# A graph token loop with frames cut as 64 and 11 nodes, the 11s in shared 32-row tiles

## The chip, the cores and the metric

The kernel runs on one core of a Trainium2 chip. The metric is the device time of one execution in microseconds (us). Engines in the profile: PE is TensorE (PEld its weight loads), DVE is VectorE, ACT is ScalarE, POOL is GpSimd, SP is SyncE, which here only issues DMAs.

## What is computed

A graph network turns 64 x 64 frames of 75 nodes with 3 features into one token of 64 numbers per frame; the tokens then pass, with 32 text rows per batch, through one attention layer and 30 steps of a feed-forward map. The change is in the first part:

```
x = einsum('btvc,co->btvo', x, W); x = einsum('uv,btvo->btuo', A, x)
x = (x + b - m) * (g * rsqrt(v + EPS)) + be        # relu after layers 0 and 1
# three such layers, widths 3 -> 128 -> 128 -> 64, then
h = x.mean(axis=2)                                  # over the 75 nodes
```

A mixes the 75 nodes of a frame and is the same for all frames and layers.

## The kernel before, in words

`setup` (from line 154) folds the constants and mixes the 3 input features with A (line 478, fp32), for 4 quarters of 5 frames x 205 groups; each product is copied out of PSUM by ScalarE (`z_whole`, line 284), split into an fp16 high and low part (lines 297 and 430) and stored to HBM (line 248) in the order in which the loop will read it. It also builds a band matrix: 20 DMAs (`band_half`, line 230) put pieces of A beside each other, so that 64 consecutive rows of a run of 375 nodes can be mixed by one matmul although frames end within them; lines 310 and 453 split it into fp16 AThi and ATlo.

`tokenise` (from line 499) is the loop: 205 groups, each of 4 units, a unit being 5 frames = 375 nodes; the units are worked on as two pairs. The five engines have their own lists of steps (`body`), written by hand and kept in order by semaphores; two groups make one turn of a hardware loop, and `par` picks one of two buffers. SyncE fetches z of the group after next (two DMAs, line 147). For one group:

- TensorE. `layer0` (line 582), called once per pair: six matmuls with 64-row tiles, two at a time, make y0 in banks 0 and 1 (384 columns each). `mix` (line 600), once per pair: a pair of units is cut into six chunks of 64 rows; a chunk touches one or two frames, 75 or 150 columns; each is three matmuls (high x high, high x low, low x high) for each unit of the pair, side by side on 64-row tiles; the result z1 lies in banks 2 to 5. `layer1`: of the first pair three fp16 matmuls per unit from the split z1 (lines 614 to 616, "split" in the prediction, in banks 5 and 4); of the second pair one fp32 matmul per unit, for the group before (line 622, "late", in banks 6 and 7; a fp32 matmul shows as two rows). The order in a body is: layer 0 of the next group, first call; both mixes; layer 0, second call; late of the group before; split of this one.
- ScalarE. y0 high parts and the whole of one half (lines 648 to 650, three instructions per call); z1 high parts and wholes (lines 655, 657, 660: five).
- VectorE. y0 low part of one half (line 715, twice), z1 low part of one unit (720), four weighings (727: bias, relu and the mean of A's columns as weights, out of PSUM), two node sums (734).
- GpSimd. y0 low part of the other half (678, twice), z1 low part of the other unit (683), two additions that halve the node sums (692).

The second mix waits for a weighing (`y1_done[1]`), as z1 and the split product share banks 4 and 5:

```
if p == 1 and late(it, 1):
    pe.wait_ge(y1_done[1], unit(it - 1, 0) + 1)
...
Z1B = 2; Y1B = ((5, 4), (6, 7))
```

`fuse` (line 764) does the rest: tokens from the node sums (line 868), attention, the feed-forward steps.

## Time and profile before

| what | us |
|---|---|
| median of 3 runs (1547.33 to 1549.05) | 1547.43 |
| span of the profiled execution | 1548.8 |
| token loop, first layer 0 to last node sum | 64.5 to 1090.2 |
| PE busy / DVE / POOL / ACT over the span | 1488.9 / 1392.2 / 1332.9 / 1224.3 |

The profile is one execution: of it the page shows the span alone, which lies within the range of the runs and 1.4 us over their median. A timeline row gives start, duration, engine, line, operation, output and inputs with their shapes; "x2" merges rows that follow each other, and the duration is then from the first start to the last end. "64\*128" after a matmul's operands is its tile: 64 rows by 128 columns of the array. A matmul's recorded duration is longer than its streaming, as matmuls overlap, so starts are compared with starts. In brackets stands the idle time of the engine ahead of the row and what ended it.

### The profile page before, as it was taken

How to read it: one execution, taken by the hardware profiler on the slowest of the kernel's cores; microseconds unless marked ns; L12 is line 12 of the kernel's file. 1: busy time of each engine (PE TensorE's matmuls, PEld its weight loads, DVE VectorE, ACT ScalarE, POOL GpSimd, SP SyncE). 2: the span in 40 equal slices, each digit the busy share in tenths (PEclk: the TensorE clock that was granted, in tenths of full speed). 3: DMA queues.
4: the chain of work that ended last, by engine and by line, in shares of the span. 5: the costliest groups of instructions: out<-in, count | busy, mean ns of one | idle time of the engine just before them, and what ended most of it. 6: DMA issues, size and time to landing. Idle time of an engine off the chain costs nothing. (4 is left out here: it accounts for less than half of the span.)

```text
span 1548.8 us, 63953 instructions
## 1 busy us (share of the span) xinstructions
PE 1488.9 (96%) x22603; PEld 1157.1 (75%) x22603; DVE 1392.2 (90%) x3311; ACT 1224.3 (79%) x2912; POOL 1332.9 (86%) x1309
## 2 busy tenths in 40 slices
PE   7499999999999999999999999999895999999998
PEld 7477777777777777777777777777784888888887
DVE  6389999999999999999999999999878999999998
ACT  3388888888888888888888888888345777877776
POOL 2289999999999999999999999999677888888887
PEclk9999999999999999999999999999986999999999
DMA  5300000000000000000000000001020000000001
GB/s 118 101 9 8 8 7 7 7 8 8 8 8 7 7 8 8 8 8 7 7 8 8 8 8 7 7 7 26 9 54 22 0 0 0 0 0 0 0 0 41
DMA packets 21671, 21.68 MB, mean 14 GB/s; under 512 B 12254, under 2 KB 19342, under 8 KB 21271
## 3 DMA queue, kind: packets, MB, share of 16 engines
q1 hardware_dynamic: 19482, 19.28, 4.7%
q0 software_dynamic: 1120, 1.44, 0.4%
q10 hardware_dynamic: 1044, 0.64, 0.2%
q8 instruction: 14, 0.23, 0.1%
q14 instruction: 11, 0.09, 0.0%
HBM read 14.43 MB, written 6.92 MB: 14 GB/s over the span
## 5 line engine op out<-in xcount | busy, mean ns | idle before, releaser
L727 DVE SCALAR_TENSOR_TENSOR y<-ps,negb,abar 128x375 f32<-128x375 f32 x820 | 459.0, 601 | 20.9 <-PE ps L622 2.1
L600 PE MATMUL ps<-AThi,y0hi 64*128 64x150 f16 (+1 forms) x4920 | 446.0, 218 | 4.1 <-POOL y0lo L678 3.9
L600 PE MATMUL ps<-ATlo,y0hi 64*128 64x150 f16 (+1 forms) x4920 | 446.1, 214 | 0.0
L600 PE MATMUL ps<-AThi,y0lo 64*128 64x150 f16 (+1 forms) x4920 | 445.8, 215 | 0.0
L678 POOL TENSOR_TENSOR y0lo<-y_whole,y0hi 128x384 f16<-128x384 f32 x410 | 375.8, 917 | 43.1 <-issue 14.9
L692 POOL TENSOR_TENSOR y<-y 128x370 f32<-128x370 f32 x410 | 400.9, 978 | 0.9 <-DVE y L727 0.8
L1307 POOL TENSOR_TENSOR rs<-var,expo 128x8 f32<-128x8 f32 x180 | 313.5, 1753 | 54.1 <-DVE var L1374 54.1
L648 ACT ACTIVATE y0hi<-ps 128x384 f16<-128x384 f32 x410 | 217.8, 531 | 149.5 <-PE ps L582 145.0
L622 PE MATMUL ps<-z_whole,W1s 128*128 128x375 f32 x820 | 313.6, 504 | 0.0
L657 ACT ACTIVATE z_whole<-ps 128x375 f32<-128x375 f32 x615 | 293.2, 535 | 0.8 <-PE ps L600 0.7
L734 DVE TENSOR_REDUCE pooledT<-y 128x380 f32 (+1 forms) x410 | 223.1, 545 | 51.7 <-POOL y L692 51.4
L600 PEld LDWEIGHTS ps<-AThi,y0hi 64*128 64x128 f16 x4920 | 237.4, 94 | 10.5 <-POOL y0lo L678 4.2
L600 PEld LDWEIGHTS ps<-ATlo,y0hi 64*128 64x128 f16 x4920 | 243.1, 95 | 0.0
L715 DVE SCALAR_TENSOR_TENSOR y0lo<-ps,y0hi 128x384 f16<-128x384 f32 x410 | 225.6, 550 | 19.4 <-ACT y0hi L648 19.4
L600 PEld LDWEIGHTS ps<-AThi,y0lo 64*128 64x128 f16 x4920 | 239.4, 94 | 0.0
L650 ACT ACTIVATE y_whole<-ps 128x384 f32<-128x384 f32 x410 | 224.1, 547 | 0.0
L683 POOL TENSOR_TENSOR z1lo<-z_whole,z1hi 128x375 f16<-128x375 f32 x205 | 184.9, 902 | 44.7 <-ACT z1hi L660 44.7
L649 ACT ACTIVATE y0hi<-ps 128x384 f16<-128x384 f32 x410 | 218.9, 534 | 0.0
L1351 PEld LDWEIGHTS ps<-w,gT 128*128 128x128 f32 x1440 | 190.4, 193 | 6.9
L622 PEld LDWEIGHTS ps<-z_whole,W1s 128*128 128x128 f32 x820 | 139.1, 189 | 72.9
L1351 PE MATMUL ps<-w,gT 128*128 128x128 f32 x1440 | 190.9, 276 | 0.0
L1371 DVE BATCH_NORM_STATS2 bn_pairs<-g 128x6 f32<-128x128 f32 x720 | 158.1, 282 | 0.0
(190 smaller groups left out, 2476.4 us busy)
## 6 DMA issues: line engine op xcount, KB each, us to landing
z_static<-z_rows SPq DMA_DIRECT2D x410, 18.0 KB
xs<-in_x_v SPq DMA_DIRECT2D x5, 720.7 KB, 9.5
z_rows<-zp SPq DMA_DIRECT2D x10, 240.0 KB
h_rows<-h SPq DMA_DIRECT2D x16, 96.0 KB, 1.8
h2r<-h_rows SPq DMA_DIRECT2D x6, 256.0 KB, 2.6
out<-h2r SPq DMA_DIRECT2D x6, 256.0 KB, 2.3
z_rows<-zp POOLq DMA_DIRECT2D x5, 240.0 KB, 3.0
h<-in_txt SPq DMA_DIRECT2D x1, 512.0 KB, 4.7
```

Of the source, the lines that this page charges most:

```text
L600: last = nc.tensor.matmul(ps[:, Z1B + 2 * p + j, f0 * V:f0 * V + w], y[rows, par, p, t * C:(t + 1) * C], a[rows, BAND0[t]:BAND0[t] + w], s ...
L622: nc.tensor.matmul(ps[:, Y1B[1][i], 0:GV], W1s[:], z1f[:, par, 1 + i, :], start=True, stop=True).then_inc(y1_ready[i], 1)
L649: nc.scalar.activation(y0hi[:, par, p, 0:HC], ps[:, Y0B, 0:HC], ACT.Relu).then_inc(y0hi_done, 1)
L650: nc.scalar.activation(y0f[:, p, :], ps[:, Y0B, 0:HC], ACT.Relu).then_inc(y0f_done, 1)
L657: nc.scalar.activation(z1f[:, par, 2 * p + i - 1, :], ps[:, Z1B + 2 * p + i, 0:GV], ACT.Identity).then_inc(z1f_done, 1)
L678: nc.gpsimd.tensor_tensor(y0lo[:, par, p, 0:HC], y0f[:, p, :], y0hi[:, par, p, 0:HC], ALU.subtract).then_inc(y0lo_by_pool, 1)
L692: nc.gpsimd.tensor_tensor(y[:, :, U1:2 * U1], y[:, :, U1:2 * U1], y[:, :, 0:U1], ALU.add).then_inc(halved, 1)
L715: nc.vector.scalar_tensor_tensor(y0lo[:, par, p, HC:2 * HC], ps[:, Y0B + 1, 0:HC], 0.0, y0hi[:, par, p, HC:2 * HC], ALU.max, ALU.subtract) ...
L727: nc.vector.scalar_tensor_tensor(y1[:, par, 2 * p + i].rearrange("p f v -> p (f v)"), ps[:, Y1B[p][i], 0:GV], negb1[:, 0:1], abar[:].rearr ...
L734: nc.vector.tensor_reduce(pooledT[:, 2 * p:2 * p + 2, bass.ds(it * GF, GF)], y1[:, par, 2 * p:2 * p + 2, :, U1:V], AX_X, ALU.add).then_inc ...
L1307: nc.gpsimd.tensor_tensor(rs[:, b, :], var[:, b, :], expo[:], ALU.pow).then_inc(rs_done, 1)
L1351: last = nc.tensor.matmul(ps[:, cn, j * P:(j + 1) * P], gT[:, b, j * P:(j + 1) * P], wf, start=False, stop=(j == CP - 1), skip_group_check ...
```

## The change

Frames are no longer cut as a run of 375 rows. Each frame's first 64 nodes fill a 64-row tile of their own (75 columns of A), and the remaining 11 nodes of its frames go, for two frames and half of the middle one, into a 32-row tile (28 rows used, 4 cleared); four units stand in four such tiles side by side (`rest`, 225 columns for three frames). The stored z, the layout of y0 and the band matrix (525 columns for 750) follow, so that `z_whole` takes three instructions for one and the band 26 DMAs for 20. `mix` now works on all four units of a group: the 32-row sets, then frames 0 and 1, then 2 to 4, ahead of which it waits for the second call's y0. The call of layer 0 no longer stands for a pair of units but for a set of frames. All z1 keeps banks 2 to 5, and layer 1 has banks 6 and 7 for both of its halves. In the bodies: ScalarE evacuates two z1 units after the second y0 call, VectorE sums the nodes of four units at once, ahead of the z1 low part, and weighs the two late units together; GpSimd does one addition ahead of the first y0 low part, and the other at the end. The token matmuls read the node sums at shifted columns. Lines that only rename or reshape are left out, and in the bodies of the engines the removed lines, which the listing above shows.

```diff
+MAIN = HALF
+REST = V - MAIN
+TAIL = P // QUART
+ZMAIN = GF * P
+ZREST = QUART * HALF
+ZW = 2 * ZMAIN + ZREST
+ZHALF = ZMAIN + P
+RESTW = 3 * V
+REST_F0 = (0, GF - 3)
+BANDW = V + 2 * RESTW
+
+
+MID = GF // 2
+SHARE = (REST + 1) // 2
...
 def band_pieces():
 
+    out = [(MAIN * i, 0, 0, MAIN) for i in range(2)]
+    for half in range(2):
+        first = REST_F0[half]
+        rows = [(n * REST, f, MAIN, REST) for n, f in enumerate(f for f in range(first, first + 3) if f != MID)]
+        rows.append((2 * REST, MID, MAIN + half * SHARE, REST - SHARE if half else SHARE))
+        for r, f, v, n in rows:
+            out += [(TAIL * q + r, V + half * RESTW + (f - first) * V, v, n) for q in range(QUART)]
     return out
...
-                    nc.scalar.activation(zf[0:ZP, k, :, q // 2, :, q % 2, :],
-                                         ps[0:ZP, n % BANKS, 0:GP].rearrange("p (h t e) -> p h t e", h=2, e=HALF),
-                                         ACT.Identity).then_inc(zf_done, 1)
+                    z = ps[0:ZP, n % BANKS, 0:GV].rearrange("p (f v) -> p f v", v=V)
+                    p, i = divmod(q, 2)
+                    m0 = p * (ZMAIN + ZREST)
+                    rest = zf[0:ZP, k, ZMAIN:ZMAIN + ZREST].rearrange("p (h q e) -> p h q e", h=2, q=QUART)[:, :, q, :]
+                    nc.scalar.activation(zf[0:ZP, k, m0:m0 + ZMAIN].rearrange("p (f i e) -> p f i e", f=GF, i=2)[:, :, i, :],
+                                         z[:, :, 0:MAIN], ACT.Identity)
+                    ends = ps[0:ZP, n % BANKS, 0:2 * RESTW].rearrange("p (h f v) -> p h f v", h=2, v=V)[:, :, 0:2, MAIN:V]
+                    nc.scalar.activation(rest[:, :, 0:2 * REST].rearrange("p h (f e) -> p h f e", f=2), ends, ACT.Identity)
+                    mid = ps[0:ZP, n % BANKS, MID * V + MAIN:MID * V + MAIN + 2 * SHARE]
+                    last = nc.scalar.activation(rest[:, :, 2 * REST:2 * REST + SHARE], mid.rearrange("p (h e) -> p h e", h=2), ACT.Identity)
+                    last.then_inc(zf_done, 1)
...
-        Y1B = ((5, 4), (6, 7))
+        Y1B = (6, 7, 6, 7)
...
+                def layer0(g, par, call, loads):
+
+                    n = g * 2 + call
                     if late(n, 1):
                         pe.wait_ge(y0f_done, n)
                         pe.wait_ge(y0lo_by_dve, n)
+                    if call == 0:
                         pe.wait_ge(zst_loaded[par], loads * (2 * 16))
+                    for t in range(3):
                         for half in range(2):
                             rows = slice(HALF * half, HALF * half + HALF)
+                            if call == 0 and t == 0:
+                                c0 = ZMAIN * (1 - half)
+                            else:
+                                c0 = P * half + (3 * call + t - 1) * C
+                            last = nc.tensor.matmul(ps[:, Y0B + half, t * C:(t + 1) * C], zst[rows, par, c0:c0 + C], W0K[rows, :],
+                                                    start=True, stop=True, skip_group_check=True)
                     last.then_inc(y0_ready, 1)
+                def mix(it, par):
+
+                    def parts(call, col):
+                        cols = slice(col, col + C)
+                        return ((y0hi[:, par, call, cols], AThi), (y0hi[:, par, call, cols], ATlo), (y0lo[:, par, call, cols], AThi))
+
+                    def main(p, f):
+                        call, t = divmod(f + 1, 3)
+                        for n, (y, a) in enumerate(parts(call, p * HC + t * C)):
+                            for i in range(2):
+                                rows = slice(HALF * i, HALF * i + HALF)
+                                last = nc.tensor.matmul(ps[:, Z1B + 2 * p + i, f * V:(f + 1) * V], y[rows], a[rows, 0:V],
+                                                        start=False, stop=(f == GF - 1 and n == 2), skip_group_check=True)
+                        return last
+
+                    def rest(half):
+                        c0 = V + half * RESTW
+                        for n, (y, a) in enumerate(parts(0, half * HC)):
+                            for q in range(QUART):
+                                rows = slice(TAIL * q, TAIL * q + TAIL)
+                                nc.tensor.matmul(ps[:, Z1B + q, REST_F0[half] * V:REST_F0[half] * V + RESTW], y[rows], a[rows, c0:c0 + RESTW],
+                                                 start=(half == 0 and n == 0), stop=False, skip_group_check=True, tile_position=(TAIL * q, 0))
+
+                    pe.wait_ge(y0lo_by_dve, it * 2 + 1)
+                    pe.wait_ge(y0lo_by_pool, it * 2 + 1)
+                    if late(it, 1):
+                        pe.wait_ge(z1f_done, it * 3)
+                    for half in range(2):
+                        rest(half)
+                    for p in range(2):
+                        for f in range(2):
+                            main(p, f)
+                    pe.wait_ge(y0lo_by_dve, it * 2 + 2)
+                    pe.wait_ge(y0lo_by_pool, it * 2 + 2)
+                    for p in range(2):
+                        for f in range(2, GF):
+                            last = main(p, f)
+                        last.then_inc(z1_ready, 1)
+
+                def layer1_split(it, u):
+
+                    pe.wait_ge(z1lo_done[u], it + 1)
+                    if late(it, 1):
+                        pe.wait_ge(y1_done[2 + u], it)
+                    o = ps[:, Y1B[u], 0:GV]
+                    nc.tensor.matmul(o, W1hi[:], z1hi[:, u, :], start=True, stop=False)
+                    nc.tensor.matmul(o, W1hi[:], z1lo[:, u, :], start=False, stop=False)
+                    nc.tensor.matmul(o, W1lo[:], z1hi[:, u, :], start=False, stop=True).then_inc(y1_ready[u], 1)
+
+                def layer1_late(it, par, i):
+
+                    pe.wait_ge(y1_done[i], it + 1)
+                    nc.tensor.matmul(ps[:, Y1B[2 + i], 0:GV], W1s[:], z1late[:, par, i, :],
+                                     start=True, stop=True).then_inc(y1_ready[2 + i], 1)
+
+                for call in range(2):
+                    layer0(0, 0, call, 1)
+
+                def body(it, par, pair):
+                    if more(it):
                         layer0(it + 1, 1 - par, 0, pair + 2)
+                    mix(it, par)
+                    if more(it):
                         layer0(it + 1, 1 - par, 1, pair + 2)
                     if late(it, 1):
+                        for i in range(2):
+                            layer1_late(it - 1, 1 - par, i)
+                    for u in range(2):
+                        layer1_split(it, u)
                 steps(pe, body)
+                pe.wait_ge(z1f_done, LAST * 3 + 3)
+                for i in range(2):
+                    layer1_late(LAST, 0, i)
...
+                def z1_whole(o, u):
+                    nc.scalar.activation(o, ps[:, Z1B + u, 0:GV], ACT.Identity).then_inc(z1f_done, 1)
+
+                for call in range(2):
+                    y0_high(0, 0, call)
+
+                def body(it, par, pair):
+                    if more(it):
                         y0_high(it + 1, 1 - par, 0)
+                    act.wait_ge(z1_ready, it * 2 + 1)
+                    for u in range(2):
+                        nc.scalar.activation(z1hi[:, u, :], ps[:, Z1B + u, 0:GV], ACT.Identity).then_inc(z1hi_done, 1)
+                    z1_whole(z1f[:], 1)
+                    if more(it):
                         y0_high(it + 1, 1 - par, 1)
+                    act.wait_ge(z1_ready, it * 2 + 2)
+                    for i in range(2):
+                        z1_whole(z1late[:, par, i, :], 2 + i)
                 steps(act, body)
...
+                def z1_low(it):
+                    pool.wait_ge(z1f_done, it * 3 + 1)
+                    nc.gpsimd.tensor_tensor(z1lo[:, 1, :], z1f[:], z1hi[:, 1, :], ALU.subtract).then_inc(z1lo_done[1], 1)
                 def halve(it, par, p):
+                    if p == 0:
+                        pool.wait_ge(y1_done[1], it + 1)
+                    else:
+                        pool.wait_ge(y1_done[3], it)
+                    y = y1[:, par, 2 * p:2 * p + 2].rearrange("p u (f v) -> p (u f) v", v=V)
+                    nc.gpsimd.tensor_tensor(y[:, :, U1:2 * U1], y[:, :, U1:2 * U1], y[:, :, 0:U1], ALU.add).then_inc(halved[p], 1)
+
+                for call in range(2):
+                    y0_low(0, 0, call)
+
+                def body(it, par, pair):
                     if late(it, 1):
                         halve(it - 1, 1 - par, 0)
+                    if more(it):
+                        y0_low(it + 1, 1 - par, 0)
+                    z1_low(it)
+                    if more(it):
                         y0_low(it + 1, 1 - par, 1)
                     if late(it, 1):
+                        halve(it, par, 1)
                 steps(pool, body)
+                halve(LAST, LAST % 2, 0)
+                halve(LAST + 1, 1 - LAST % 2, 1)
...
+                def weigh(n, par, u):
+
+                    dve.wait_ge(y1_ready[u], n + 1)
+                    nc.vector.scalar_tensor_tensor(y1[:, par, u, :], ps[:, Y1B[u], 0:GV], negb1[:, 0:1], abar[:],
+                                                   ALU.max, ALU.mult).then_inc(y1_done[u], 1)
+
+                def pool_nodes(it, par):
+
+                    u0, u1 = units(it)
+                    if u0 == 0:
+                        dve.wait_ge(halved[0], it + 1)
+                    if u1 == QUART:
+                        dve.wait_ge(halved[1], it)
+                    past = GF if u0 else 0
+                    sums = pooledT[:, past:past + QUART * QF].rearrange("p (q f) -> p q f", q=QUART)
+                    nc.vector.tensor_reduce(sums[:, u0:u1, LAST * GF:QF] if u0 else sums[:, u0:u1, bass.ds(it * GF, GF)],
+                                            y1[:, par, u0:u1, :].rearrange("p q (f v) -> p q f v", f=GF)[:, :, :, U1:V],
+                                            AX_X, ALU.add).then_inc(pooled, 1)
+
+                for call in range(2):
+                    y0_low(0, 0, call)
+
+                def body(it, par, pair):
+                    if more(it):
                         y0_low(it + 1, 1 - par, 0)
                     if late(it, 2):
+                        pool_nodes(it - 2, par)
+                    z1_low(it)
                     if late(it, 2):
+                        dve.wait_ge(pooled, it - 1)
                     if late(it, 1):
+                        for u in range(2, QUART):
+                            weigh(it - 1, par, u)
+                    if more(it):
                         y0_low(it + 1, 1 - par, 1)
+                    for u in range(2):
+                        weigh(it, par, u)
                 steps(dve, body)
+                pool_nodes(LAST - 1, 1)
+                dve.wait_ge(pooled, LAST)
+                for u in range(2, QUART):
+                    weigh(LAST, 1, u)
+                for it in (LAST, LAST + 1):
+                    pool_nodes(it, it % 2)
+                dve.wait_ge(pooled, LAST + 2)
+                nc.vector.tensor_copy(pooledT[:, 2 * QF + GF - 2:2 * QF + GF], pooledT[:, 2 * QF - 2:2 * QF])
```

## Rows read from the trace of the kernel before

**Rows 1.** Busy time by stage, token loop: us; busy us (instructions) by engine; clock, DMA, GB/s
```profile
64.50:1090.50 1026.00, 1015.57 (x19270) 749.27 (x19270) 941.12 (x1845) 878.84 (x2255) 944.01 (x1025) 1.00 0.03 8
```

**Rows 2.** One line's instructions, z1 low part on GpSimd, 602.2 to 1071.3 us
```profile
L683 POOL TENSOR_TENSOR z1lo<-z_whole,z1hi x95: 897/902/908, 605.2 to 1069.3; 128x375 f16<-128x375 f32 x95
```

**Rows 3.** Timeline of TensorE's matmuls, one group: start, duration, engine, line, operation
```profile
602.24 0.34 PE L582 MATMUL ps<-W0K,z_static 64*128 64x128 f16 x6
602.42 0.20 PE L600 MATMUL ps<-AThi,y0hi 64*128 64x75 f16 x2
...
602.53 0.23 PE L600 MATMUL ps<-AThi,y0hi 64*128 64x150 f16 x2
...
603.39 0.20 PE L600 MATMUL ps<-AThi,y0lo 64*128 64x75 f16 x2
603.52 0.21 PE L600 MATMUL ps<-AThi,y0hi 64*128 64x75 f16 x2
...
604.51 0.20 PE L600 MATMUL ps<-AThi,y0lo 64*128 64x75 f16 x2
604.54 0.33 PE L582 MATMUL ps<-W0K,z_static 64*128 64x128 f16 x6
604.80 1.53 PE L622 MATMUL ps<-z_whole,W1s 128*128 128x375 f32 x4
606.17 0.32 PE L614 MATMUL ps<-z1hi,W1hi 128*128 128x375 f16 x1
...
606.97 0.32 PE L616 MATMUL ps<-z1hi,W1lo 128*128 128x375 f16 x1
607.23 0.34 PE L582 MATMUL ps<-W0K,z_static 64*128 64x128 f16 x6
```

**Rows 4.** The same view, VectorE, same group
```profile
601.84 1.63 DVE L727 SCALAR_TENSOR_TENSOR y<-ps,negb,abar 128x375 f32<-128x375 f32 x3
...
605.11 0.54 DVE L734 TENSOR_REDUCE pooledT<-y 128x380 f32 x1
605.74 0.61 DVE L727 SCALAR_TENSOR_TENSOR y<-ps,negb,abar 128x375 f32<-128x375 f32 x1
```

**Rows 5.** The same view, ScalarE; in brackets the idle time ahead and its releaser
```profile
602.70 0.49 ACT L648 ACTIVATE y0hi<-ps 128x384 f16<-128x384 f32 x1 [0.61 <-PE ps L582]
...
603.83 0.51 ACT L655 ACTIVATE z1hi<-ps 128x375 f16<-128x375 f32 x1
...
606.39 0.60 ACT L650 ACTIVATE y_whole<-ps 128x384 f32<-128x384 f32 x1
```

**Rows 6.** The same view, GpSimd
```profile
605.16 0.90 POOL L683 TENSOR_TENSOR z1lo<-z_whole,z1hi 128x375 f16<-128x375 f32 x1 [0.21 <-ACT z1hi L660]
606.02 0.97 POOL L692 TENSOR_TENSOR y<-y 128x370 f32<-128x370 f32 x1
```

**Rows 7.** The same view, TensorE at the loop's end
```profile
1085.96 0.32 PE L616 MATMUL ps<-z1hi,W1lo 128*128 128x375 f16 x1
1086.12 1.43 PE L622 MATMUL ps<-z_whole,W1s 128*128 128x375 f32 x4
```

**Rows 8.** The same view, setup: SyncE's queue and ScalarE
```profile
14.70 0.20 ACT L291 ACTIVATE rc<-rc 128x2 f32<-128x2 f32 x1 [0.47 <-DVE r L370]
...
15.52 6.70 SPq L230 DMA_DIRECT2D band<-in_AT  x10
...
37.12 0.90 ACT L310 ACTIVATE AThi<-band,sc 128x750 f16<-128x750 f32 x1
...
51.05 0.49 ACT L284 ACTIVATE z_whole<-ps 123x384 f32<-123x384 f32 x1 [1.57 <-PE ps L478]
...
52.60 7.43 SPq L248 DMA_DIRECT2D z_rows<-zp  x6
```

**Rows 9.** The same view, TensorE and VectorE at the loop's end
```profile
1083.80 1.53 PE L622 MATMUL ps<-z_whole,W1s 128*128 128x375 f32 x4
...
1088.33 1.90 DVE L734 TENSOR_REDUCE pooledT<-y 128x10 f32<-128x380 f32 x4
```

More of the change, by code:

```diff
@@ L227, in band_half @@
             eng.wait_ge(band_clear, 1)
[L228 to L230 removed]
+            for row, c0, v, n in pieces[half::2]:
+                eng.dma_start(band[row:row + n, c0:c0 + V], AT[v:v + n, :]).then_inc(band_loaded[half], 16)
         def whole(k):
[L233 removed]
+            return zf[0:ZP, k, :]
         def high(k):
[L236 removed]
+            return zp[0:ZP, k, 0, :]
         def low(k):
[L239 removed]
+            return zp[0:ZP, k, 1, :]
         with nc.Block() as block:
@@ L358, in x_max @@
                                      apply_absolute_value=True).then_inc(x_reduced, 1)
-                v_.memset(ps[:, 0:BANKS, GV:GP], 0.0).then_inc(pad_clear, 1)
+                for k in range(ZK):
+                    last = v_.memset(zf[:, k, ZMAIN:ZMAIN + ZREST].rearrange("p (q e) -> p q e", e=TAIL)[:, :, 2 * REST + SHARE:TAIL], 0.0)
+                last.then_inc(pad_clear, 1)
                 link(v_.memset(mx[:], 0.0))
@@ L542, in steps, with more, units @@
             body(LAST - 1, 1, LAST // 2 - 1)
-            body(LAST, 0, LAST // 2 - 1, last=True)
+            body(LAST, 0, LAST // 2 - 1)
         def late(n, k):
             return not isinstance(n, int) or n >= k
-        def unit(it, p):
-            return it * PAIRS + p
+        def more(it):
+            return not isinstance(it, int) or it < LAST
+        def units(it):
+            return 0 if not isinstance(it, int) or it <= LAST else 2, QUART if late(it, 1) else 2
         with nc.Block() as block:
@@ L575, in layer0 @@
                         pe.wait_ge(y0lo_by_dve, n)
-                    if p == 0 or isinstance(it, int) and it == 0:
+                    if call == 0:
                         pe.wait_ge(zst_loaded[par], loads * (2 * 16))
-                    for t in range(CHUNKS // 2):
+                    for t in range(3):
                         for half in range(2):
                             rows = slice(HALF * half, HALF * half + HALF)
-                            c0 = p * HC + t * C
-                            last = nc.tensor.matmul(ps[:, Y0B + half, t * C:(t + 1) * C], zst[rows, par, c0:c0 + C],
-                                                    W0K[rows, :], start=True, stop=True, skip_group_check=True)
@@ L584, in layer0 @@
-                    last.then_inc(y0_ready, 1)
-                def mix(it, par, p, last_one):
-                    n = unit(it, p)
-                    if last_one:
-                        pe.wait_ge(y0lo_by_dve, n + 1)
-                    if p == 1 or not late(it, 1):
-                        pe.wait_ge(y0lo_by_pool, n + 1)
-                    if p == 1 and late(it, 1):
-                        pe.wait_ge(y1_done[1], unit(it - 1, 0) + 1)
-                    for t in range(CHUNKS):
-                        f0, w = SPAN[t]
-                        for y, a in ((y0hi, AThi), (y0hi, ATlo), (y0lo, AThi)):
-                            for j in range(2):
-                                rows = slice(HALF * j, HALF * j + HALF)
-                                last = nc.tensor.matmul(ps[:, Z1B + 2 * p + j, f0 * V:f0 * V + w],
-                                                        y[rows, par, p, t * C:(t + 1) * C], a[rows, BAND0[t]:BAND0[t] + w],
-                                                        start=(t == 0 and y is y0hi and a is AThi),
-                                                        stop=(t == CHUNKS - 1 and y is y0lo), skip_group_check=True)
-                    last.then_inc(z1_ready, 1)
@@ L867, in make_tokens @@
             b = g * BG + j
-            last = nc.tensor.matmul(ps[0:T, bank(g), j * D:(j + 1) * D], frames[:, b * T:(b + 1) * T],
+            f0 = b * T + (GF if (b + 1) * T > 2 * QF else 0)
+            last = nc.tensor.matmul(ps[0:T, bank(g), j * D:(j + 1) * D], pooledT[:, f0:f0 + T],
                                     W2s[:], start=True, stop=True)
```

200 lines of the change are left out of this document (45 added, 155 removed).

## The prediction

> **What bounds the kernel now.** I read the stages first: between 64.5 and 1090.5 us, two thirds of the span, the four engines that compute are all busy for 86 to 99% of the time at the full granted clock, so shares alone don't say which one sets the pace [rows 1]. The period does: 95 of the steps "z1 low part" start between 605.2 and 1069.3 us, 94 periods, so one group takes 464.1 / 94 = 4.937 us [rows 2]. Then I followed TensorE through one group [rows 3] and asked of every gap whether it waits for anything. From 602.24: layer 0, first call, 0.18; mix of the first pair 1.00 (its last matmuls at 603.39 stream 0.03); a gap of 0.10; mix of the second pair 1.02; layer 0, second call, with the change to the fp32 step, 0.26; that fp32 step (two matmuls, four rows) 1.37; six fp16 matmuls of layer 1 and the way back to 64-row tiles 1.06 (0.16 each, 0.10 for the way back). The gap of 0.10 is a wait for VectorE: three weighings run from 601.84 to 603.47, and the second mix begins 0.05 later [rows 4]. Without it the sum is 4.89, with it 4.99, and 4.937 lies between: TensorE's own work is the bound, with a small wait in about every second group. ScalarE waits 0.61 for TensorE in the group [rows 5] and GpSimd 0.21 for ScalarE [rows 6]; neither is late for TensorE.
>
> **The change, part by part, for one group of five frames.**
>
> *Mix.* Before, each of the 36 matmul pairs covers one or two frames, 750 columns x 3 terms x 2 pairs = 4500 column steps in 1.00 + 1.02 = 2.02 us. After, 30 pairs of 75 columns and 6 sets of four 32-row tiles with 225 columns. Pairs of 75 columns follow each other by 0.033 to 0.04 (602.42 to 602.53 is three of them) [rows 3]: at 0.035, 30 x 0.035 = 1.05. No 32-row tile is in this trace. At the granted 2.4 GHz the 4500 columns are 1.875 us, which leaves 0.145 / 36 = 0.004 a pair on top; by that, a set of four that overlap fully is 225 / 2.4 GHz + 0.004 = 0.0975, six are 0.585. Two at a time, as the 64-row tiles do, would make it 1.17. I take 0.585, since 64-row tiles overlap fully in the rows. Mix: 1.635, that is 0.385 less.
>
> *Changes of tile shape.* The 32-row sets stand between 64-row layer 0 and 64-row pairs, so each group has two more changes of tile height. What the trace shows is 64 to 128 rows and back: after the last fp16 matmul at 606.97 (0.16 of stream) the next 64-row one starts at 607.23, 0.10 idle; after layer 0 at 604.54 (0.18) the fp32 step starts at 604.80, 0.08 idle, and its four rows take 1.53 against 1.43 where the matmul ahead has the same tile [rows 3, 7]. No semaphore ends these gaps: the next weights are loaded only then, while within one shape they load under the running matmul. I take 0.09 for each change, 0.18 a group; bounds are 0 (a change of height among row tiles may need nothing) and 0.36 (0.18 each, as at the fp32 step). The Trainium skill, "TensorEngine Tiling (Array Packing)", section "Tiling Modes", says that changing the tiling mode drains TensorE, and counts 64-row and 32-row tiles as different modes; by it both changes cost a drain, and without it the sum below would be 0.18 less and end on the other side. The gaps of 0.08 to 0.10 here agree for 64 against 128 rows; no row shows 64 against 32.
>
> *Layer 1 on two banks.* The bank numbers become (6, 7, 6, 7): the two fp32 products of the group before ("late") and the two split products of this one share banks 6 and 7. So each split product now waits until VectorE has weighed the late product in its bank, and everything on TensorE queues behind it: the other split product, layer 0 and the next mix. Let S be the start of the fp32 step. Its first product reaches VectorE at S + 0.94 (604.80 to 605.74, where VectorE had been free since 605.65) [rows 3, 4]. The weighing takes 0.61 and TensorE goes on 0.05 after, so the first split product starts at S + 1.60, not at S + 1.37. The second late product is ready about 0.63 after the first (two rows of 0.315, a quarter of 1.37 without the 0.10), so weighing ends at S + 1.57 + 0.60 and the second split product starts at S + 2.22; it could have started at 1.60 + 0.48 = 2.08. New wait: 0.23 + 0.14 = 0.37. The wait of the second mix for VectorE (0.05 on average) goes, since z1 has banks 2 to 5 to itself.
>
> *A wait in front of mix.* It now needs all of z1 of the group before to be evacuated, and ScalarE does that on both sides of three layer-0 instructions. As a ring: sets 0.585, change 0.09, 20 pairs 0.70, last matmul to ScalarE 0.25, eight instructions 0.51 + 7 x 0.379 (from the end of the one at 603.83 to the end of that at 606.39 is 2.65 for seven) [rows 5], back to TensorE 0.05: 4.84. That is under the sum below, so it costs nothing while TensorE is slower; it is the floor of any gain.
>
> *VectorE and GpSimd.* Two node sums become one of twice the size; VectorE gets about 0.1 a group back, off the path. GpSimd's five instructions stay five and only change places: its wait of 0.21 moves, and nobody waits for it: its z1 low part, behind three of ScalarE's instructions and 0.90 long, would end near S + 1.9, before S + 2.22. Zero, covered by those 0.3. VectorE's second y0 low part, now behind two weighings, ends about 0.1 ahead of the layer 0 that needs it; without that cover its delay would add one to one.
>
> *Period after*: 0.18 + 0.09 + 0.585 + 0.09 + 1.05 + 0.26 + 1.60 + 0.62 + (0.48 + 0.10) = 5.055. Against 4.937 that is 0.118 more, for 204 groups with a group ahead of them: +24 us.
>
> *Outside the loop.* Each z product is copied by three instructions for one: 0.49 now, about 0.4 + 0.2 + 0.2 after, overlapped to some 0.2 more; hidden, as ScalarE waits 1.57 for TensorE each time, except for the last: +0.2 [rows 8]. The band comes in 26 DMAs for 20, 13 on SyncE and 13 on GpSimd's queue: three more at 0.67 on SyncE, done by about 24 us, while the first reader runs at 37.12; covered by 13 us, 2 us if not, and GpSimd's next use of its queue is as late. The cast of the band shrinks (525 columns for 750, of 0.90), beside TensorE's work. The stores of z have half the pieces, each twice as long; six of them take 7.43 on SyncE at the end of the setup: between 0 and -3, taken as 0. Fetching z stays two DMAs of 18 KB a group. At the end the late products wait for the weighing of the split ones: the second split product is out at S + 2.9, weighed at 3.5, and the sum of one group (about 0.86) takes VectorE to 4.3; two weighings to 5.4, an addition of 0.97 on GpSimd to 6.5 [rows 6], a sum and a small copy: 7.3, against 6.4 now (1083.80 to 1090.23) [rows 9]: +0.9.
>
> *Sum*: 24 + 0.2 + 0.9 = +25. The profiled execution spans 1548.8, 1.4 over the median of the runs, 1547.4; what lies around the span isn't shown separately. On the median: 1573. A difference of 0.2%, 3.1 us, is about what a measurement of this kernel can tell from no change.
>
> **Rivals.**
> *Other side: no drain between 64 and 32 rows* (0.27). If TensorE loads the 32-row weights under the running 64-row matmuls, the period is 4.875, 0.062 less than now: 204 x -0.062 + 1.1 = -12, 1536. It decides where the two changes together cost under 0.06 us. For: the tiles share the wide output. Against: every change of height that rows 3 show has an idle gap of 0.08 to 0.10. The ring of 4.84 keeps it from more than about -20 even with faster pairs.
> *The sets of four don't overlap fully* (0.13). At two at a time the sets cost 0.585 more: +119 on top, 1692; a third of that loss gives 1613. For: no row has four streams. Against: two overlap without loss. The Trainium skill, "TensorE: Matmul & The Clock Gate", section "Part 3: Packing small matmuls", gives 3.07 times, not 4, as measured for four 32-row tiles; by that figure the sets would cost 0.18 more and the time be about 1609, an estimate.
> *The wait moves elsewhere and the parts cancel* (0.04): the period within 0.015 of now, 1547.
>
> **How the numbers follow.** The forecast has 0.56; its own range, with pairs at 0.033 to 0.04 and changes of 0.15 to 0.25 together, is 1560 to 1588. The range reaches down to the rival without drains and takes in a small part of the sets' loss: 1533 to 1600; what lies beyond (a full two-at-a-time loss, a gain at the floor) has under 0.2. Faster by over 0.2%: 0.27; within: 0.06 (the cancelling case and the edges of the others); slower: 0.67.
>
> **What would show it.** Right: a period near 5.05; TensorE's idle time before the first split matmul laid to VectorE's weighing, 0.2 and then 0.14; gaps of some 0.09 on both sides of the 32-row sets; sets 0.1 apart. Wrong: no gap at the sets, or sets 0.2 apart, or TensorE waiting for z1's evacuation ahead of the sets. If the period falls under 4.92, the tile change is where I erred.

## The result, and the profile after

The changed kernel takes 1611.03 us (median of 3 runs, 1610.92 to 1613.28) against 1547.43: ratio 1.0411, 95% interval 1.0395 to 1.0426. It is slower, as forecast, but by 63.6 us where the forecast was 25.6, and lies above the range of 1533 to 1600. The profiled execution spans 1611.4.

Two views of the profile after: the busy time of the token loop (stretch, TensorE, its weight loads, VectorE, ScalarE, GpSimd; it answers to [rows 1]), and the z1 low part on GpSimd ([rows 2]).

```profile
62.10:1155.70 1093.60, 1028.29 (x21730) 619.75 (x21730) 949.38 (x1642) 900.10 (x2255) 934.50 (x1025) 1.00 0.03 8
```

```profile
L723 POOL TENSOR_TENSOR z1lo<-z_whole,z1hi x190: 898/902/910, 132.1 to 1128.7; 128x375 f16<-128x375 f32 x190
```

The clock is again fully granted, so it is no part of the difference. 189 periods take 996.6 us: 5.273 a group, for 4.938 before and 5.055 forecast. Most of the loss is in the loop: from the first layer 0 to the last it takes 66.9 us more. Around it the setup is 2.4 shorter (the first layer 0 starts at 62.18, not 64.54), the loop's end 0.9 longer, and the part behind the loop, from the last node sum on, 2.9 shorter (455.7 us for 458.6). That last part was not edited; in the runs below it varies between 451 and 458 us, so 2.9 is within what it varies by.

The timeline of TensorE's matmuls in one group (it answers to [rows 3]; pairs of 75 columns are left out):

```profile
602.97 0.32 PE L656 MATMUL ps<-z1hi,W1lo 128*128 128x375 f16 x1
603.38 0.34 PE L605 MATMUL ps<-W0K,z_static 64*128 64x128 f16 x6
603.71 0.28 PE L629 MATMUL ps<-AThi,y0hi 32*128 32x225 f16 x4
603.82 0.27 PE L629 MATMUL ps<-ATlo,y0hi 32*128 32x225 f16 x4
...
604.21 0.27 PE L629 MATMUL ps<-AThi,y0lo 32*128 32x225 f16 x4
...
605.45 0.33 PE L605 MATMUL ps<-W0K,z_static 64*128 64x128 f16 x6
605.71 1.53 PE L661 MATMUL ps<-z_whole_late,W1s 128*128 128x375 f32 x4
607.48 0.32 PE L654 MATMUL ps<-z1hi,W1hi 128*128 128x375 f16 x1 [0.23 <-DVE y L765]
607.63 0.32 PE L655 MATMUL ps<-z1lo,W1hi 128*128 128x375 f16 x1
607.79 0.32 PE L656 MATMUL ps<-z1hi,W1lo 128*128 128x375 f16 x1
608.04 0.32 PE L654 MATMUL ps<-z1hi,W1hi 128*128 128x375 f16 x1
...
608.36 0.32 PE L656 MATMUL ps<-z1hi,W1lo 128*128 128x375 f16 x1
608.61 0.34 PE L605 MATMUL ps<-W0K,z_static 64*128 64x128 f16 x6
608.88 0.28 PE L629 MATMUL ps<-AThi,y0hi 32*128 32x225 f16 x4
```

VectorE in the same group (it answers to [rows 4]):

```profile
605.87 0.55 DVE L760 TENSOR_TENSOR z1lo<-ps,z1hi 128x375 f16<-128x375 f32 x1
606.72 1.17 DVE L765 SCALAR_TENSOR_TENSOR y<-ps,negb,abar 128x375 f32<-128x375 f32 x2 [0.30 <-PE ps L661]
607.81 0.55 DVE L755 SCALAR_TENSOR_TENSOR y0lo<-ps,y0hi 128x384 f16<-128x384 f32 x1
```

The sets of four (L629) follow each other by 0.10. The fp32 step starts at S = 605.71; its two products are weighed from 606.72 to 607.89, and the split products start at 607.48 and 608.04, the second 0.15 after the weighing's end. Then comes what the forecast does not have: from the last split matmul to layer 0 it is 0.25 in one group (608.36 to 608.61) and 0.41 in the other (602.97 to 603.38), and from there to the first set 0.27 and 0.33. The two groups of a hardware-loop turn differ; in the kernel before the first of these steps is 0.26 in both. Run 7 below shows that this is the loop's turn.

The means of all groups between 130 and 1050 us, from the start of one step to the start of the next, taken from the matmul records, beside the prediction's terms:

| step of TensorE | forecast | after |
|---|---|---|
| layer 0, first call, to the sets | 0.27 | 0.308 |
| sets to pairs | 0.675 | 0.696 |
| 30 pairs | 1.05 | 1.042 |
| layer 0, second call | 0.26 | 0.262 |
| fp32 step to first split matmul | 1.60 | 1.761 |
| split matmuls to layer 0 | 1.20 | 1.204 |
| period | 5.055 | 5.273 |

That "split matmuls to layer 0" agrees is luck: it is made of two parts that miss in opposite directions, from the first split product to the second 0.56 (0.62 forecast) and from the second to layer 0 0.64 (0.58).

The waits of the loop, 120 to 1120 us (engine, line, what it waited for: total, times, longest):

```profile
PEld ps L654 <- issue: 204.6, 380, 0.8
...
PEld ps L605 <- issue: 71.6, 189, 0.5
...
PE ps L654 <- DVE y L765: 43.7, 190, 0.2
```

The largest wait is put down to "issue", that is to nothing the view can name, and only 43.7 to VectorE. The runs below show what hides in it.

### The profile page after: what moved, and what is told of

Its sections match the earlier page's. It is cut to its first block and busy times, and to the rows that moved or that the text cites. A ratio compares the mean times of both kernels' runs of the same rounds, so it can differ in the third digit from the quotient of the medians.

```text
span 1611.4 us, 67814 instructions
## 1 busy us (share of the span) xinstructions
PE 1498.5 (93%) x25063; PEld 1029.0 (64%) x25063; DVE 1399.5 (87%) x3112; ACT 1247.6 (77%) x2952; POOL 1324.5 (82%) x1312
## 5 line engine op out<-in xcount | busy, mean ns | idle before, releaser
L661 PE MATMUL ps<-z_whole_late,W1s 128*128 128x375 f32 x820 | 313.7, 504 | 0.2 <-DVE y L765 0.2
L620 PE MATMUL ps<-AThi,y0hi 64*128 64x75 f16 x4100 | 234.4, 195 | 0.0
L620 PE MATMUL ps<-ATlo,y0hi 64*128 64x75 f16 x4100 | 233.3, 196 | 0.0
L620 PE MATMUL ps<-AThi,y0lo 64*128 64x75 f16 x4100 | 231.3, 193 | 0.0
L620 PEld LDWEIGHTS ps<-AThi,y0hi 64*128 64x128 f16 x4100 | 197.2, 94 | 38.1 <-issue 38.1
L705 ACT ACTIVATE z1hi<-ps 128x375 f16<-128x375 f32 x410 | 175.7, 482 | 50.2 <-PE ps L620 50.2
L620 PEld LDWEIGHTS ps<-ATlo,y0hi 64*128 64x128 f16 x4100 | 200.4, 94 | 0.0
L777 DVE TENSOR_REDUCE pooledT<-y 128x760 f32 (+2 forms) x206 | 191.7, 930 | 0.2 <-POOL y L732 0.2
L695 ACT ACTIVATE z_whole_late<-ps 128x375 f32<-128x375 f32 x410 | 187.7, 546 | 0.0
L661 PEld LDWEIGHTS ps<-z_whole_late,W1s 128*128 128x128 f32 x820 | 139.1, 189 | 73.3 <-issue 0.6
```

The source lines that it names most:

```text
L620: last = nc.tensor.matmul(ps[:, Z1B + 2 * p + i, f * V:(f + 1) * V], y[rows], a[rows, 0:V], start=False, stop=(f == GF - 1 and n == 2), sk ...
L661: nc.tensor.matmul(ps[:, Y1B[2 + i], 0:GV], W1s[:], z1late[:, par, i, :], start=True, stop=True).then_inc(y1_ready[2 + i], 1)
L777: nc.vector.tensor_reduce(sums[:, u0:u1, LAST * GF:QF] if u0 else sums[:, u0:u1, bass.ds(it * GF, GF)], y1[:, par, u0:u1, :].rearrange("p ...
```

## The experiments

All were timed beside the kernel before, whose medians were 1548.7, 1548.8, 1545.8 and 1548.4 in the four lots; ratios are to the kernel before of the same lot, with the 95% interval. Edits are against the changed kernel unless another is named.

**1. The tile change, alone.** The tails go as 64-row pairs of the same 225 columns, six of them.

```
-for q in range(QUART):
-    rows = slice(TAIL * q, TAIL * q + TAIL)
...
+for i in range(2):
+    rows = slice(HALF * i, HALF * i + HALF)
+    nc.tensor.matmul(ps[:, Z1B + 2 * half + i, ...], y[rows], a[rows, c0:c0 + RESTW],
...
```

> The changed kernel with its 32-row sets replaced by 64-row pairs: the same six steps of 225 columns, but two matmuls to a step and no change of tile height. It leaves out half of the tails' product (the first half of the tails goes to units 0 and 1 only, the second to units 2 and 3). Theory (each change of tile height between 64 and 32 rows costs 0.09 to 0.10 us, two a group, on TensorE's path): the gaps at both sides of the six steps go, the period falls by 0.19 from 5.27 to about 5.08, 204 groups, so some 39 us under the changed kernel, near 1572. Rival (another engine or a ring over the evacuation of z1 sets the pace, the gaps are idle time anyway): the time stays at 1611.

Measured 1578.41, ratio 1.0182 (1.0165 to 1.0199): 33 less than the changed kernel (39 expected), period 5.12. Sets to pairs falls from 0.696 to 0.588, so six sets of four cost as much time as six pairs, and the change back to 64 rows costs 0.11. Layer 0 to the mix falls from 0.274 to 0.178 in one group of a turn, as in the kernel before, so the change to 32 rows costs 0.10. In the other group, the one behind the loop's turn (run 7), it stays at 0.333. The rest of the loss, some 30 us, is not that of the tile changes.

**2. The sets twice.**

```
-for half in range(2):
+for half in (0, 1, 0, 1):
     rest(half)
```

> The changed kernel with each of the six sets of four 32-row tiles made a second time, right behind the first six; the tails' share of z1 is thus not the reference's. In the trace of the changed kernel the sets follow each other by 0.10. Theory (four tiles overlap fully, a set of 225 columns costs 0.098): the step from the sets to the pairs grows by 0.59 a group, TensorE stays the bound and the time grows by 205 x 0.59 = 121, to about 1732. Rival (sets overlap only in part and the 0.10 hides it, since the next steps pay): more than 0.8 a group, 1775 and up. If something else hides part of the sets: less than 110.

Measured 1732.91, ratio 1.1206 (1.1187 to 1.1226): 121.9 more. Sets to pairs grows by 0.584, 0.097 a set of 225 columns. At 2.4 GHz 225 columns are 0.094, so the four tiles overlap fully, and nothing hides them.

**3. The shared bank.** The second late product moves to one of z1's banks, so only one split product shares a bank with a late one.

```
-Y1B = (6, 7, 6, 7)
+Y1B = (7, 6, 6, 2)
...
-pe.wait_ge(y1_done[2 + u], it)
+pe.wait_ge(y1_done[2 * u], it)
...
-pe.wait_ge(y1_done[i], it + 1)
+if i == 0:
+    pe.wait_ge(y1_done[1], it + 1)
+elif more(it):
+    pe.wait_ge(z1lo_done[0], it + 2)
```

The sets also wait for the weighing of the product in bank 2.

> The changed kernel with other banks for layer 1: the second late product goes to z1's bank 2, which is free by then, and split and late products no longer wait for the weighing of the one just before. All of the result is computed. Theory (the wait for VectorE's weighing costs 0.39 ahead of the first split product and 0.08 ahead of the second): late to split falls from 1.76 to 1.37 and the two split products need 0.95; but VectorE's second y0 low part, behind two weighings, then holds layer 0 until about 3.0 after the mix, so the period falls from 5.27 only to about 5.0: near 1560. The loop's turn, exposed by 0.21 in every second group, should be hidden again once no wait stands just ahead of it. Rival (the wait only moves: TensorE waits as long for VectorE at layer 0): above 1600.

Measured 1624.43, ratio 1.0487 (1.0469 to 1.0504), slower than the changed kernel: the rival won. The fp32 step to the first split matmul falls from 1.761 to 1.495, but split to layer 0 grows from 1.204 to 1.443. The rows of one group (TensorE and VectorE):

```profile
602.40 1.30 DVE L770 SCALAR_TENSOR_TENSOR y<-ps,negb,abar 128x375 f32<-128x375 f32 x2 [0.30 <-PE ps L666]
...
603.62 0.55 DVE L760 SCALAR_TENSOR_TENSOR y0lo<-ps,y0hi 128x384 f16<-128x384 f32 x1
603.69 0.32 PE L658 MATMUL ps<-z1hi,W1lo 128*128 128x375 f16 x1
...
604.27 0.34 PE L605 MATMUL ps<-W0K,z_static 64*128 64x128 f16 x6 [0.25 <-issue]
```

VectorE's second y0 low part is queued behind both late weighings and ends at 604.17; layer 0 starts 0.10 later. This is the cover of 0.1 that the prediction named: gone, the delay adds one to one. These two steps nearly cancel (0.27 less, 0.24 more). What makes the run slower is the third: layer 0 to the sets grows from 0.308 to 0.394. The wait added there is a step of its own, just ahead of the first set (604.62; whether it makes up all of the growth was not tried; PEldq is the sequencer that issues TensorE's weight loads, durations in ns):

```profile
L637 PEldq EVENT_SEMAPHORE  x1: 51/51/51, 604.5 to 604.5; - x1
```

**4. The same with VectorE's order changed**, the second y0 low part between the two late weighings.

```
-for u in range(2, QUART):
-    weigh(it - 1, par, u)
+weigh(it - 1, par, 2)
 y0_low(it + 1, 1 - par, 1)
+weigh(it - 1, par, 3)
```

> As borrow, and VectorE makes the second y0 low part between the two late weighings. All of the result is computed. Theory: now nothing of VectorE is late for TensorE; the ring through the evacuation of z1 (4.84) is next, so the period comes to 4.85 to 4.9 and the time to 1520 to 1535, under the kernel before. Rival (the tile changes and the loop's turn are what the change costs, not the banks): above 1565.

Measured 1545.48, ratio 0.9979 (0.9966 to 0.9992), period 4.941: 65.6 less than the changed kernel. Two edits, one to the banks and one to VectorE's order, take the whole loss away while the tile changes stay. The gain expected beyond that (1520 to 1535) did not come; the waits say why (120 to 1120 us):

```profile
PEld ps L666 <- DVE z1lo L765: 90.2, 195, 0.6
```

The second late product now waits for z1's low part, in z1's bank. The 90.2 is idle time of the weight loads; on TensorE's own steps it is 0.13 a group (fp32 step to first split matmul 1.495, for 1.369 in the kernel before). Another 0.09 a group stands ahead of the sets, which in every second group wait for ScalarE's z1 (0.456 after layer 0, for 0.276 in the other).

**5. z1 earlier.** On top of 4, TensorE makes all pairs of one unit pair and then all of the other, so ScalarE can start on z1 sooner.

```
-for p in range(2):
-    for f in range(2):
-        main(p, f)
 pe.wait_ge(y0lo_by_dve, it * 2 + 2)
 pe.wait_ge(y0lo_by_pool, it * 2 + 2)
 for p in range(2):
-    for f in range(2, GF):
+    for f in range(GF):
```

> The run borrow_reorder (second late product in a bank of z1, VectorE's second y0 low part between the late weighings: 1545.5) with one more edit: TensorE makes all fifteen pairs of unit pair 0 and then all fifteen of unit pair 1, so that ScalarE gets the first z1 banks 0.53 ahead of the step's end instead of 0.32. Nothing is left out. In borrow_reorder the second late product waits 0.13 a group for VectorE's z1 low part, and in every second group the 32-row sets wait for ScalarE's evacuation of z1. Theory (these two are what is left of the bank waits): both go, the step from the late products to the first split product falls from 1.50 to about 1.37, the period to 0.18 + 0.09 + 0.585 + 0.09 + 1.05 + 0.26 + 1.37 + 1.06 + 0.10 for the loop turn = 4.79, 0.15 under 4.941: about 1515. Rival (GpSimd, 4.7 of busy time a group, or ScalarE's ring is the bound by then): the waits come back at layer 0 or at the sets, and the time stays within 1530 to 1546. The bound of GpSimd alone, 4.75, would let the theory's figure through.

Measured 1522.99, ratio 0.9841 (0.9824 to 0.9857): 1.6% under the kernel before, clear of the noise. The fp32 step to the first split matmul is 1.407 and the period 4.834, 0.05 over the expectation: TensorE still waits a little for z1's low part (65.4 us over the loop), and layer 0 to the sets stands at 0.369.

The same edit alone on the changed kernel is the control.

> The changed kernel with the pairs of the mix in the order of p0first_all alone (all of unit pair 0, then all of unit pair 1), the banks, the waits of layer 1 and VectorE's order as in the changed kernel. Nothing is left out. Theory (the changed kernel's first split product waits for the late product's weighing, not for z1): z1's earlier evacuation is worth nothing, 1609 to 1613. Rival (the gain of p0first_all is that of the order, whatever the banks): some 20 less, about 1590.

Measured 1614.08, ratio 1.0431 (1.0413 to 1.0448), 1 us above the theory's range: worth nothing. With both split products behind the late ones' weighing, an earlier z1 has nobody waiting for it.

**6. The order of two waits.** Ahead of a split product:

```
-pe.wait_ge(z1lo_done[u], it + 1)
 if late(it, 1):
     pe.wait_ge(y1_done[2 + u], it)
+pe.wait_ge(z1lo_done[u], it + 1)
```

> The changed kernel with one edit: ahead of each split product the wait for the weighing stands before the wait for the z1 low part, instead of behind it. Nothing is left out. In the trace of the changed kernel TensorE's sequencer takes the weighing's wait as an instruction of its own (it ends 0.04 after the weighing at 607.33), the weight load follows with the other wait at 607.44 and the matmul at 607.48, 0.146 after the weighing in all 408 cases; in the kernel before the wait for a weighing stood in the weight load itself and the matmul came 0.058 after. Theory (the wait written last is carried by the weight load, the one ahead of it costs an instruction of its own): the weighing's wait moves into the weight load, 0.146 becomes about 0.06, the step from the fp32 step to the first split product falls from 1.76 to 1.67 and the period by about 0.09: 205 x 0.09 = 18, so about 1593. Rival (the 0.09 belongs to the change from the fp32 step to fp16, or to the late weighing): 0.146 stays and the time is 1611.

Measured 1594.56, ratio 1.0303 (1.0285 to 1.032): 16.5 less, from exchanging two lines. The fp32 step to the first split matmul falls from 1.761 to 1.672. The expectation's bracket has the rule the wrong way round: the weight load carries the wait written first, the one written second becomes a step of the sequencer of its own, as in the instructions of the changed kernel's line 652 (the later wait, 600 to 610 us):

```profile
L652 PEldq EVENT_SEMAPHORE  x4: 51/51/51, 602.0 to 607.9; - x4
```

And the waits of this run, 120 to 1120 us:

```profile
PEld ps L654 <- DVE y L765: 198.7, 386, 0.7
```

What stood under "issue" (204.6) now has its name.

The same on VectorE, on top of it: the wait for the late product ahead of the one for the older node sum.

```
 dve.wait_ge(y1_ready[u], n + 1)
+if past is not None:
+    dve.wait_ge(pooled, past)
```

> The run swapwait (1594.6) with the same exchange on VectorE: ahead of the first late weighing the wait for the late product stands before the wait for the earlier node sum. Nothing is left out. In swapwait that weighing starts 1.006 after the fp32 step starts, behind a wait instruction of VectorE's own; the prediction had 0.94. Theory (the second late product, ready about 1.53 after the step starts, sets the second weighing and so the second split product; the first weighing has slack): the first weighing starts at 0.94 and the first split product 0.06 earlier, but the second weighing stays at 1.57, the gap between the two split products grows by as much, and the time stays 1592 to 1597. Rival (the first weighing's lateness is on the path): 205 x 0.06 = 13 less, about 1582.

Measured 1593.59, ratio 1.03 (1.0283 to 1.0317): no difference, as the theory had it. TensorE and VectorE in one group:

```profile
602.62 1.53 PE L661 MATMUL ps<-z_whole_late,W1s 128*128 128x375 f32 x4
604.22 0.33 PE L654 MATMUL ps<-z1hi,W1hi 128*128 128x375 f16 x1
...
604.86 0.33 PE L654 MATMUL ps<-z1hi,W1hi 128*128 128x375 f16 x1
```

```profile
603.56 1.24 DVE L767 SCALAR_TENSOR_TENSOR y<-ps,negb,abar 128x375 f32<-128x375 f32 x2 [0.23 <-PE ps L661]
```

The first weighing starts at S + 0.94 and the first split product at S + 1.60, both exactly the forecast's figures, and nothing is gained: the second split product starts at S + 2.24 (2.32 in the changed kernel, 2.24 in swapwait), since it hangs on the second late product.

**7. The loop's turn.** Four groups a turn instead of two.

```
-with eng.Fori(1, LAST // 2 - 1) as k:
-    body(k * 2 + 1, 1, k)
-    body(k * 2 + 2, 0, k)
+with eng.Fori(0, (LAST - 4) // 4) as k:
+    body(k * 4 + 3, 1, k * 2 + 1)
...
+    body(k * 4 + 6, 0, k * 2 + 2)
```

> The changed kernel with four groups to one turn of the hardware loop instead of two, nothing else. Theory (TensorE's branch at the loop's end is exposed, 0.125 ahead of layer 0 and 0.06 to 0.1 ahead of the sets, in every second group, because a wait just ahead of it keeps the sequencer from running ahead): half of that goes, 0.05 a group, 10 us: near 1601. Rival (the long gap in every second group belongs to the buffer's parity or to another engine): 1611.

Measured 1602.83, ratio 1.0351 (1.0333 to 1.0368): 8.2 less; the period falls by 0.056, all of it at the two steps that differ within a turn (split to layer 0, 1.204 to 1.169; layer 0 to the sets, 0.308 to 0.288). The long steps now stand in one group of four, 1.27 and 0.333, for 1.135 and 0.274 in the other three. The kernel before with the same edit:

> The kernel before with four groups to a turn of the hardware loop instead of two. Nothing is left out. Theory (in the kernel before the sequencer runs ahead over the loop's end, so the turn is hidden; it is the changed kernel's wait ahead of the last split product that shows it): within 3 us of the kernel before. Rival (a loop turn costs TensorE 0.2 in any kernel): 102 turns of 0.2 become 51, about 10 us less, some 1537.

Measured 1551.71, ratio 1.0013 (1.0002 to 1.0024): no gain. The turn costs nothing there.

The traces show why. The loop's branch is a step of TensorE's sequencer. First a turn of the kernel before (line 539 is its loop), then the branch of the changed kernel (line 555) that belongs to the matmuls at 602.97 and 603.38 above:

```profile
L539 PEldq COMPARE_BRANCH  x1: 208/208/208, 611.2 to 611.2; - x1
611.86 0.32 PE L616 MATMUL ps<-z1hi,W1lo 128*128 128x375 f16 x1
612.11 0.34 PE L582 MATMUL ps<-W0K,z_static 64*128 64x128 f16 x6
```

```profile
L555 PEldq COMPARE_BRANCH  x1: 207/207/207, 602.8 to 602.8; - x1
```

Before, the branch ends 0.45 ahead of the start of the last split matmul: the sequencer has run ahead, and takes the turn while the engine still has matmuls to do. After, the branch comes behind the second split product's wait; it ends 0.04 behind the start of the last split matmul, and layer 0 follows it by 0.37. Over all turns between 130 and 1050 us the branch ends 0.47 ahead before (93 turns) and 0.02 behind after (87); from its end to layer 0 it is 0.72 and 0.38. The two edits of the changed kernel together:

> The changed kernel with the order of the two waits exchanged as in swapwait (1594.6) and four groups to a loop turn as in unroll4 (1602.8 for 1611.0). Nothing is left out. Theory (0.09 a group of the second wait's instruction and 0.2 a turn of the loop are separate costs on TensorE's path): the gains add, 16 + 8 = 24, about 1586. Rival (both are the same waiting time of TensorE's sequencer): no more than swapwait alone, 1592 to 1596.

Measured 1589.98, ratio 1.0286 (1.0266 to 1.0305): 4.6 under swapwait, between theory and rival, with intervals that overlap; the periods, 5.186 and 5.159, differ by 5.5 us over the loop. The turn's cost and the waits' order overlap in part; how, the runs do not settle.

**8. The best version.** 5 with four groups a turn:

> p0first_all with four groups to a turn of the hardware loop instead of two. Nothing is left out. Theory (each loop turn costs TensorE about 0.2 where a wait late in the body keeps its sequencer from running ahead; unroll4 on the changed kernel gained 8 us): if the waits of p0first_all are short, TensorE sets the pace and half the turns go: 5 to 10 us under p0first_all, about 1507. Rival (another engine sets the pace in p0first_all, or without waits the turn is hidden as in the kernel before): the same time within 3 us.

Measured 1518.23, ratio 0.9807 (0.979 to 0.9823), period 4.801: 4.8 under p0first_all, just short of the theory's 5 to 10, so the turn still has a small share there, and 30 us under the kernel before beside it. And the same with two waits ahead of the sets exchanged:

```
 if late(it, 2):
     pe.wait_ge(y1_done[3], it - 1)
 if late(it, 1):
     pe.wait_ge(z1f_done, it * 3)
```

> p0first_all_unroll4 (1518.2) with the last two waits ahead of the 32-row sets exchanged, so that the wait for the weighing in z1's bank stands before the one for ScalarE's evacuation. Nothing is left out. In p0first_all the first set starts 0.146 after that weighing ends in every second group, behind a wait instruction of its own; with four groups to a turn the step from layer 0 to the sets is 0.325 on average, 0.273 where nothing is late. Theory (the wait that ends last then sits in the weight load): up to 0.09 less in a part of the groups, 0.325 becomes about 0.29, 5 to 10 us: about 1511. Rival (ScalarE's evacuation or GpSimd, 4.7 of work a group, ends at the same time): 1516 to 1521.

Measured 1531.86, ratio 0.9889 (0.9872 to 0.9905): 13.6 slower, outside both expectations. Layer 0 to the sets grew from 0.325 to 0.419. TensorE's rows:

```profile
605.73 0.34 PE L607 MATMUL ps<-W0K,z_static 64*128 64x128 f16 x6
606.13 0.28 PE L631 MATMUL ps<-AThi,y0hi 32*128 32x225 f16 x4
```

Four waits stand in front of the sets. The trace has the weighing's wait still in a step of its own, now together with another and with a second step behind it, so the rule of two waits did not carry over to four; what decides which wait the weight load carries stays open.

## Why the prediction missed

**Right.** The bound: TensorE's own steps. The mix: 30 pairs 1.042 (1.05), sets 0.097 each (0.0975), changes of tile shape about 0.09 and 0.11 (0.09 each). The Trainium skill, "TensorEngine Tiling (Array Packing)", section "Tiling Modes", has TensorE drain when the mode changes; the gaps on both sides of the sets and the 33 us of run 1 agree. The Trainium skill, "TensorE: Matmul & The Clock Gate", section "Part 3: Packing small matmuls", has 3.07 times for four tiles of 32 rows; here the measurement decides, and a set of four takes no longer than a pair of the same columns (0.097). Right too: that sharing banks 6 and 7 is the largest cost; that the ring through ScalarE is not the bound (no wait for z1 appears ahead of the sets); the loop's end (+0.9, as forecast).

**The step that failed** is "New wait: 0.23 + 0.14 = 0.37" with what follows it, the end of the group at S + 2.80. The new wait came to 0.39 + 0.09 = 0.48, and the end stands at S + 2.965. One term was too small and one was missing.

- *The way back from VectorE.* The term "TensorE goes on 0.05 after" was read from a wait of the kernel before that is carried by the matmul's own weight load. The new wait is the second of two in front of its instruction, and takes 0.146. It starts the second split product at S + 2.32 where the forecast has 2.22; swapwait gives 0.09 of this 0.10 back, 16.5 us. The first split product was 0.16 late for the same reason and for the weighing's start at S + 1.005, but swapwait_both shows that the latter share costs nothing.
- *The hardware loop's turn* has no term in the sum. It cost nothing before, and before_unroll4 confirms it. After, the second split to layer 0 takes 0.64 on average where 0.58 was forecast, and layer 0 to the sets 0.308 for 0.27: 0.10 a group together. unroll4 halves it (0.056). The branch rows of run 7 show the reason: before, TensorE's sequencer takes the turn 0.47 ahead of the last split matmul; after, the second split product's wait stands ahead of the branch, which ends 0.02 behind that matmul's start, and layer 0 has to wait for the sequencer.

With the sets' 0.02 these make the 0.218 a group, 44 us over 204 groups; the setup, 2.6 shorter than forecast, and the unedited part behind the loop, 2.9 shorter, take some back, which leaves the 38 us by which the forecast missed. The setup's row that answers to the last of [rows 8], SyncE's stores:

```profile
50.97 6.92 SPq L252 DMA_DIRECT2D z_rows<-zp  x6
```

They start 1.63 earlier and take 0.51 less, 2.1 of the 2.4. Only the 0.51 is the stores' own term, given as 0 to -3 and taken as 0; what starts them earlier was not tried.

**The rivals.** No drain, and sets that overlap in part, are refuted by runs 1 and 2. "The wait moves elsewhere and the parts cancel" did not happen in the change; a wait that moves is seen in borrow, at VectorE's queue, and there the parts did not cancel. The range was too narrow because every term in it was taken from rows of the kernel before, where no wait late in TensorE's body ends last. Its own range also doesn't follow from its bounds: pairs at 0.033 to 0.04 are 0.99 to 1.20 a group, and with changes of 0.15 to 0.25 the time is 1555 to 1618, not 1560 to 1588. Worked out so it would have held 1611, but by luck: pairs (1.042) and changes (0.20) came out near the values taken, and what was off stood in other terms.

## What to carry to other kernels

Sharing a PSUM bank between an early and a late product ties TensorE to the other engine's queue: before saving a bank, ask who empties it and what is queued ahead of that; moving one VectorE instruction and one bank was worth 66 us, twice what the tile changes cost (33). Where two semaphores guard an instruction on the path, try both orders: the one that ends last is cheapest where the instruction itself carries it, and with more than two the order has to be tried, not reasoned. A price for "engine goes on after a wait" holds for the form of wait that it was read from, and a wait late in the body of a loop can expose the loop's own turn.

## What was not expected of the hardware

- A wait that stands as a step of its own: 0.146 from VectorE's end to the first matmul, against 0.058 where the weight load carries it; 0.09 a time, and the profile books it under "issue".
- A turn of the hardware loop that costs TensorE about 0.2 in one kernel (twice 0.1 a group) and nothing in another with the same loop: the branch itself takes the sequencer 0.21 in both, and counts where the sequencer has no lead left.
- Four 32-row tiles in a stream: 0.097 for a set of 225 columns, no more than a pair of 64-row tiles.
